# Moving the attention product behind the solve, and the output addition behind the scaling, in a chunked delta-rule scan

## The diff under test

Two calls move, one on each of two engines. In TensorE's `chunk`, `attend` of the chunk before is called behind `solve` instead of ahead of it, in both halves. In VectorE's `chunk`, `output` is called behind `update` instead of ahead of it, in both halves. All functions called are unchanged, as are the operations, sizes, buffers and semaphores.

```diff
@@ TensorE, chunk @@
                 from_state(c, r % 2, 0)
                 if before:
                     add_to_state(b, rb, ib, 1)
+                solve(c, r, i, 0, not before)
+                if before:
                     attend(b, rb, ib, 0, b0)
-                solve(c, r, i, 0, not before)
                 from_state(c, r % 2, 1)
                 add_to_state(c, r, i, 0)
+                solve(c, r, i, 1, not before)
                 if before:
                     attend(b, rb, ib, 1, b0)
-                solve(c, r, i, 1, not before)
@@ VectorE, chunk @@
                 residual(c, r, i, 0)
                 if not first:
                     new_state(c - 1, 1)
+                update(c, 0)
+                if not first:
                     output(c - 1, q, 0)
-                update(c, 0)
                 residual(c, r, i, 1)
                 new_state(c, 0)
+                update(c, 1)
                 if not first:
                     output(c - 1, q, 1)
-                update(c, 1)
```

## What the kernel has to compute

```python
def step(S, x):
    qt, kt, vt, bt, gt = x
    S = S * jnp.exp(gt)[..., None, None]
    kv = jnp.einsum('bhk,ebhkv->ebhv', kt, S)
    delta = (vt[None] - kv) * bt[..., None]
    S = S + kt[None, :, :, :, None] * delta[..., None, :]
    ot = jnp.einsum('bhk,ebhkv->ebhv', qt * scale, S)
    return (S, ot)
_, o = jax.lax.scan(step, S0, xs)
```

## The kernel as it stood

| what | value |
|---|---|
| time, median of 3 runs (range) | 1361.76 us (1361.24 to 1364.95) |
| the profiled execution: time, span | 1365.12 us, 1363.3 us |
| TensorE (PE) busy | 1172.5 us, 86% of the span |
| VectorE (DVE) busy | 866.5 us, 64% |
| GpSimd (POOL) busy | 528.3 us, 39% |
| ScalarE (ACT) busy | 500.1 us, 37% |
| granted TensorE clock, mean | 0.936 of full speed |

### One profiled run, no edit

The page is one execution under the profiler, slowest core; times in us unless marked ns, Lnnn a source line. Parts: engine busy times, 40 slices in busy tenths (PEclk is TensorE's granted clock), DMA queues, the critical chain, the costliest instruction groups (busy, mean ns, idle before and its releaser), DMA issues. The chain is left out here.

```text
span 1363.3 us, 25957 instructions
## 1 busy us (share of the span) xinstructions
PE 1172.5 (86%) x7702; PEld 542.1 (40%) x7702; DVE 866.5 (64%) x1580; ACT 500.1 (37%) x1131; POOL 528.3 (39%) x666
## 2 busy tenths in 40 slices
PE   6899999999999869999999997577991068999978
PEld 3323333333333324444444554344440035555544
DVE  4465666666656500554544566588999957888876
ACT  1144455555545401122221334556110035555531
POOL 1277777777777500000000000354121046676720
PEclk9899999999999979999999998877896579999989
DMA  5477888878888541200000314277215253443401
GB/s 187 145 255 256 258 273 259 256 255 275 260 257 268 166 185 45 79 0 0 1 0 0 124 35 72 62 177 177 78 39 162 46 179 72 84 78 72 83 15 68
DMA packets 212730, 180.70 MB, mean 133 GB/s; under 512 B 158031, under 2 KB 173647, under 8 KB 212530
## 3 DMA queue, kind: packets, MB, share of 16 engines
q1 hardware_dynamic: 185490, 92.99, 24.5%
q0 software_dynamic: 25920, 84.96, 20.2%
q10 hardware_dynamic: 1248, 1.91, 0.4%
HBM read 150.54 MB, written 29.27 MB: 132 GB/s over the span
## 5 line engine op out<-in xcount | busy, mean ns | idle before, releaser
L422 POOL DMA_INDIRECT arena<-P_scratch,arena x324 | 308.8, 953 | 112.1 <-issue 82.5
L748 PE MATMUL psum<-arena 128*128 128x512 f32 x648 | 307.7, 615 | 21.6 <-DVE arena L1109 15.5
L1109 DVE TENSOR_TENSOR arena<-psum,arena 128x512 f32<-128x512 f32 x324 | 215.3, 687 | 94.6 <-PE psum L748 46.8
L521 ACT ACTIVATE arena<-arena 128x512 f32<-128x512 f32 x324 | 201.6, 630 | 196.9 <-DVE arena L1109 194.0
L748 PEld LDWEIGHTS psum<-arena 128*128 128x128 f32 x648 | 114.0, 190 | 217.9 <-DVE arena L1109 115.5
L428 POOL MEMSET accT<- 128x512 f32 x1 | 0.5, 525 | 295.1 <-DVE xt L1179 295.1
L931 PE MATMUL psum<-accT,arena 64*32 64x256 f32 x1280 | 55.3, 396 | 68.4 <-DVEq L1341 67.3
L817 PE MATMUL psum<-arena 128*128 128x512 f32 x240 | 108.0, 593 | 0.6 <-ACT arena L540 0.6
L822 PE MATMUL psum<-arena,hT 128*128 128x512 f32 x240 | 107.9, 592 | 0.0
L455 POOL TENSOR_TENSOR arena<-accT,arena 128x512 f32<-128x512 f32 x79 | 82.3, 1042 | 41.1 <-issue 35.4
L761 PE MATMUL psum<-arena 128*32 128x512 f32 x648 | 87.6, 613 | 3.9 <-ACT arena L521 3.9
(11 more groups left out here) (208 smaller groups left out, 1683.2 us busy)
## 6 DMA issues: line engine op xcount, KB each, us to landing
arena<-ea_T SPq DMA_DIRECT2D x27, 768.0 KB, 5.9
arena<-P_scratch,arena POOLq DMA_INDIRECT x324, 3.8
L_scratch<-arena SPq DMA_DIRECT2D x40, 128.0 KB, 2.3
A_scratch<-arena SPq DMA_DIRECT2D x40, 128.0 KB, 1.7
arena<-KV_scratch SPq DMA_DIRECT2D x20, 256.0 KB, 2.7
accT<-X_scratch SPq DMA_DIRECT2D x80, 64.0 KB, 2.0
accT<-A_scratch SPq DMA_DIRECT2D x80, 64.0 KB, 2.1
arena<-wih_T SPq DMA_DIRECT2D x1, 3072.0 KB
```

Source lines behind the costliest of these rows:

```text
L422: nc.gpsimd.indirect_dma_start(pg[:, k % PGN, :], None, P_dram, bass.IndirectOffsetOnAxis(ap=srci[:, k:k + 1], axis=0)).then_inc(landed[k ...
L521: nc.scalar.activation(rl[:, k % RLN, :], pg[:, k % PGN, :], ACT.Relu).then_inc(S["relu_ok"], 1)
L748: nc.tensor.matmul(psum[:, k % RB, :], ea[:, k // LAST % 2, (k % LAST) * TP:(k % LAST + 1) * TP], a["w1e"], start=True, stop=True).then_in ...
L1109: nc.vector.tensor_tensor(pg[:, slot, :], psum[:, k % RB, :], pg[:, slot, :], ALU.add)\
```

## On the chip

Slower: a run takes 2.3% more time than it did.

| what | before | after |
|---|---|---|
| time, median (range) | 1361.5 us (1361.15 to 1364.95) | 1394.41 us (1391.82 to 1395.42) |
| ratio to before, 95% interval | | 1.0233 [1.0211, 1.0256] |
| span of the profiled execution | 1363.3 us | 1393.5 us |

The kernel became slower by 33 us. That lies inside the range given (1369 to 1399 us), 10 us above the likeliest time.

What follows compares the result with a forecast made beforehand. TensorE was taken to set the scan's pace, 2.50 us for each of 80 halves. Adding 0.47 us a half, less 0.18 for an earlier residual, gave +0.29 us, +23 us, hence 1384 us, range 1369 to 1399.

Steps and rivals of the forecast that it cites:

- the term that carried it: Scan, TensorE: solve stays 1.85 us behind the state product, attention's 0.51 us comes after it; +0.47 us a half.
- The slots: TensorE's times in a half of the scan: 0.61 us for the solve, 0.51 us for attention.
- give-back: VectorE's residual starts earlier behind the state product, 0.48 instead of 0.84 us; up to 0.36 us a half, 0.18 taken.
- The number of halves: Scan: the added time per half was multiplied by 80 halves; +0.29 us a half made +23 us.
- The way to the other side: Scan: residual moves up by over 0.47 us, small scaling gaps vanish; about 0.15 us a half won, 1350 us; faster 0.07.

## Afterwards

### Why the prediction was right, and where it was off

**The main cause.** The kernel took 1394.41 us instead of 1361.5 (ratio 1.0233 [1.0211, 1.0256]) because the attention product no longer fills TensorE's wait for the residual, the two VectorE operations between the state product and the solve. In the new order TensorE stands idle for 0.56 to 0.59 us ahead of each solve in the steady part of the scan, where a half takes 2.92 us instead of 2.52. Moving TensorE's calls alone gives the whole loss (1394.65 us), moving VectorE's alone gives none (ratio 1.0006 [0.9997, 1.0016]). Leaving out the first of the residual's two operations, the decay factor on the state product, gives back 46 us in the new order and 2.6 us in the old one. So the loss is the residual's length, exposed by the move, and not a cost of the attention product in its new place.

**The direction and the term that carried it: right.** The prediction said that the wait from state product to solve had nearly no slack and would keep its 1.85 us, while the attention product's slot would be added behind the solve. The trace after has 1.84 us from the one start to the other (1190.55 to 1192.39). The 1.85 us had been read in the half whose solve came right behind the residual; the other half had 1.97 us before (1195.92 to 1197.89) and has 1.81 us after.

**The slots: nearly right.** For the solve 0.61 us and for attention 0.51 us had been read from the old order, where the solve followed attention. In the new order they are 0.49 and 0.59 us, 1.08 instead of 1.12 in sum. The half forecast without any give-back, 2.97 us, came out at 2.92 us.

**The number of halves: partly luck.** The prediction multiplied by all 80 halves. In the steady part, 64 of them, a half takes 2.52 us before and 2.92 after, and that part grew by 25.5 us. Over 80 halves 0.40 us would be 32 us, close to the 33 us measured, but the first 15 halves do not show it: they took 48.0 us in the profiled execution before and 49.6 us in the one after. They hold single waits of up to 3.3 us and a granted clock of 0.77 (1090 to 1130 us), and they vary: with VectorE's move alone, where the time did not change, they took 43.5 us. The whole scan grew by 27.5 us in these two executions, whose spans differ by 30.2 us; the rest of the 33 us cannot be placed from them.

**The give-back: the step that was wrong.** The prediction took off 0.18 us a half, since the residual needs only the first half of the state product and VectorE would be free sooner. The residual starts 0.81 us behind the state product's start now, and it started 0.84 and 0.80 us behind it before (1193.46 to 1194.30, 1195.92 to 1196.72): no give-back to speak of. Two readings had been wrong.

- The estimate put the end of the first four matmuls at half of the product's 0.66 us. When the residual of the changed kernel was made to wait for all eight, its wait grew by 0.08 us only (0.295 to 0.376 us), so the first four are done just ahead of the others. In the trace they run side by side: the records have a median of 388 ns each, and 16 of them fit into 0.66 us. The Trainium skill, page "TensorEngine Tiling (Array Packing)", section "Tiling Modes", says that different tiles can do their weight loads and matmuls in parallel; the trace agrees, with those 388 ns and 0.66 us.
- The prediction took VectorE's scaling, which ended at 1196.53, for what held the residual back. But the residual's row of before carried its own answer: VectorE was already idle for 0.19 us and waiting for the state product (L931), so clearing VectorE's way could not help. After the change that wait is 0.27 to 0.30 us, and the start is where it was. The row of before:

```profile
1196.72 0.42 DVE L1356 TENSOR_TENSOR arena<-psum,arena 128x256 f32<-128x256 f32 x1 [0.19 <-PE psum L931]
```

Without this give-back the prediction's own sum was +0.47 us a half, +38 us, about 1399 us; with the full give-back it was +9 us. The measured +33 us lies near the first. A range that ran from one to the other held the time; a centre put midway between a measured distance and a hoped one was 10 us too low.

**The way to the other side.** The prediction had 1350 us for the case that the solve follows the state update at once. The order can nearly do that, though by another way: with the residual's first operation left out, TensorE runs almost without a gap (39.67 of 40 us busy), and the kernel takes 1348.41 us. What kept the change from it is the distance between state product and solve, 1.84 us against the 1.18 us or so that TensorE needs for the state product and the state update (two starts 0.59 us apart each).

**VectorE's move: neutral in time.** The old wait for the scaling, 0.2 us ahead of the state update in one half of a chunk, did vanish: the state update follows the state product after 0.59 us. It took both moves: with VectorE's alone the 0.20 us stay, and with TensorE's alone the state update waits for 0.31 and 0.56 us. It bought nearly nothing, because the solve behind it waits anyway; with TensorE's move alone a steady half takes 2.97 us, with both 2.92.

**How much the start of the operation itself takes.** With the decay operation left out, what is left of the residual starts 0.70 us behind the state product, 0.11 us sooner than the decay operation did. In the trace of the changed kernel a register operation of 57 to 75 ns stands in front of the decay operation, whose factor is addressed by the chunk's number. It may be a part of the 0.11 us, but it is shorter than that and was not tried by itself: the cause of the 0.11 us stays open.

### What to carry to other kernels

On an engine that works in order, independent work is worth its length only between two dependent steps whose wait is otherwise uncovered; before moving such a filler, measure the wait it leaves (here 1.84 us, of which 1.18 us stay covered) against the one it goes to (here already covered but for 0.2 us). If a row says that an engine was idle until another, do not count on freeing the first engine earlier: here the start stayed at 0.81 us. And which order is better can turn with the length of one step: with a residual of two operations the old order won by 33 us, with its first operation left out the new order won by 12 us (1348.41 against 1360.38).

### What the runs showed of the hardware

Eight small matmuls on separate parts of the array, issued one after the other in two groups of four, report almost together: 0.08 us lies between the groups where the whole product takes 0.66 us. Waiting for the first group alone, instead of both, won 0.08 us, far less than the share of the work would suggest. The hand-over between engines was steady in this loop: 0.15 us from a matmul's recorded end to the scaling of the solve's result (1193.07 to 1193.22), and 0.10 to 0.15 us from the residual's end to the solve. The Trainium skill, page "Perfetto Trace Analysis", section "Tensor Engine Instruction (MATMUL, LD_WEIGHTS)", has the recorded end of a matmul as an estimate, with the semaphore pushed only after PSUM has acknowledged the data. A consumer that starts behind the recorded end, as here by 0.15 us, agrees with that.
